# Re-timed moves in a fused convolution and expert kernel: a later mix, second moments in one piece, half of each unit's rows written later, and first products over two bank sets

**Trace summary.** How to read it: one execution, slowest core, us unless ns; L and a number is a source line. 1 busy time by engine, 2 the same in 40 slices (tenths; PEclk the granted TensorE clock), 3 DMA queues, 4 the chain that set the end, 5 groups by cost and what they waited for, 6 DMA issues and landing times.

```text
span 1107.2 us, 30073 instructions
## 1 busy us (share of the span) xinstructions
PE 948.2 (86%) x11582; PEld 833.7 (75%) x11582; DVE 496.8 (45%) x1629; ACT 564.2 (51%) x1174; POOL 434.4 (39%) x473
## 2 busy tenths in 40 slices
PE   2568778889899896999869998799979998689998
PEld 1457667778788786888868888688878887568677
DVE  6111231333464464543646455464454546444355
ACT  4434424446675653656547665466554454454331
POOL 4000010560117563275643756247560566500261
PEclk9577765686999995998979988699966999599999
DMA  6546954453828364383654848456564533311112
GB/s 153 131 91 140 295 113 108 99 145 77 191 54 226 97 158 128 90 225 92 151 135 111 214 102 187 104 117 180 126 135 105 137 101 87 83 40 36 33 47 63
DMA packets 172844, 135.79 MB, mean 123 GB/s; under 512 B 63830, under 2 KB 159350, under 8 KB 172256
## 3 DMA queue, kind: packets, MB, share of 16 engines
q1 hardware_dynamic: 158930, 110.46, 40.5%
q0 software_dynamic: 12288, 22.04, 7.8%
q10 hardware_dynamic: 1486, 1.38, 0.5%
HBM read 85.59 MB, written 48.23 MB: 121 GB/s over the span
## 4 chain that ended last, share of the span: by engine, by line
PE 32%; issue 5%; DMA 5%; DVE 5%; ACT 3%; POOL 3%; DVEq 1%; ACTq 0%; POOLq 0%
PE kg L1294 5%; PE kg L1439 4%; PE e L1328 4%; PE hy L1398 4%; PE hy L1408 4%; DMA got<-yrows,pos 3%; PE back L1454 3%; PE e L1454 3%; PE back L1340 1%; PE hy L1389 1%; PE misc L1361 1%; DVEq L1109 1%; POOL xrows L632 1%; ACT kb L734 1%; ACT tn L749 1%
## 5 line engine op out<-in xcount | busy, mean ns | idle before, releaser
L734 ACT ACTIVATE kb<-kg 112x896 f32<-112x896 f32 x224 | 205.6, 918 | 187.9 <-PE kg L1294 186.8
L1294 PE MATMUL kg<-rT,wk 98*112 98x112 f32 x1792 | 269.8, 315 | 33.4 <-ACT kb L734 26.0
L632 POOL DMA_INDIRECT xrows<-tn,pos x192 | 189.2, 986 | 248.2 <-DVE pos L1089 119.8
L1294 PEld LDWEIGHTS kg<-rT,wk 98*112 98x112 f32 x1792 | 233.9, 207 | 59.8 <-ACT kb L734 40.0
L652 POOL DMA_INDIRECT got<-yrows,pos x192 | 184.7, 962 | 195.4 <-issue 136.3
L1328 PE MATMUL e<-kb,win 112*32 112x64 f32 x6272 | 199.4, 290 | 16.5 <-DMA gate_bias<-in_L_ffn_gate_b_dram 7.9
L785 ACT ACTIVATE hT<-hy,staged 128x128 f32<-128x128 f32 x420 | 131.1, 366 | 138.1 <-PE hy L1398 135.1
L1328 PEld LDWEIGHTS e<-kb,win 112*32 112x32 f32 x6272 | 169.1, 129 | 37.8 <-issue 18.6
L1110 DVE COPY staged<-table 128x642 f32 x210 | 106.9, 509 | 161.1 <-DVE yo L1119 150.9
L1398 PE MATMUL hy<-xT,staged 128*128 128x128 f32 x840 | 147.9, 303 | 1.6 <-issue 1.3
L1408 PE MATMUL hy<-staged,hT 128*128 128x128 f32 x840 | 142.3, 296 | 3.7 <-ACT hT L785 2.3
(11 more groups left out here) (140 smaller groups left out, 868.7 us busy)
## 6 DMA issues: line engine op xcount, KB each, us to landing
win<-xpad SPq DMA_DIRECT2D x56, 784.0 KB
xin<-xrows SPq DMA_DIRECT2D x48, 256.0 KB
yrows<-yo SPq DMA_DIRECT2D x48, 256.0 KB
t_row<-in_x_dram SPq DMA_DIRECT2D x64, 112.0 KB
xpad<-xs SPq DMA_DIRECT2D x240, 28.0 KB
out_dram<-t_row SPq DMA_DIRECT2D x56, 112.0 KB
xs<-in_x_dram SPq DMA_DIRECT2D x48, 112.0 KB
xrows<-tn SPq DMA_DIRECT2D x4, 896.0 KB, 15.7
```

Of the source, the lines that this page charges most:

```text
L632: pool.indirect_dma_start(xrows[n % 2], bass.IndirectOffsetOnAxis(ap=pos[n % 2][:, i:i + 1], axis=0), tn[:, c * C:(c + 1) * C], None) \
L734: act.activation(kb[:, lo:lo + 8 * PATCHES].rearrange("p (h k) -> p h k", h=2), kg[0:WIN, :].rearrange("p (h k) -> p h k", h=2)[:, :, 0:4 ...
L1294: mm = pe.matmul(kg_bank[j % 2][0:WIN, i * PATCHES:(i + 1) * PATCHES], wk[:, at:at + WIN], r[:, :, :, b4 + i], start=True, stop=True, skip ...
```

**Starting point.**

| what | value |
|---|---|
| time, median of 3 (lowest to highest) | 1095.94 us (1092.79 to 1105.02) |
| profiled execution | 1109.32 us, span 1107.2 us, mean granted clock 0.863 |
| TensorE busy, matmul / weight load | 948.2 us (86%) / 833.7 us |
| ScalarE busy | 564.2 us (51%) |
| VectorE busy | 496.8 us (45%) |
| GpSimd busy | 434.4 us (39%) |
| DMA moved | 135.79 MB, mean 123 GB/s |

**Task.**

```python
x = x + conv(ln_c(x))                 # position-dependent 7x7 filters, 16 channel groups
t = to_tokens(x)                      # 4 x 3136 tokens of 128
t = t + ffn(ln_t(t))                  # 8 experts, hidden 256, the best 2 of each token

# conv:
r = relu(batchnorm(x @ w_reduce))                   # 32 channels
kgen = (r @ w_span + b_span)                        # 16 x 49 filter values of each position
out = einsum('bhwgk,bhwkgc->bhwgc', kgen, patches)  # 7x7 patches of the padded x

# ffn:
probs = softmax(x @ gate_w + gate_b); top2
acc = sum over experts of weight * (gelu(x @ w1 + b1) @ w2 + b2)
```

**Modification.**

- The mix runs four beats behind its gather instead of three; the scatters are spread over beats 10 to 32 instead of 10 to 34, the gathers over 43 to 62 instead of 43 to 61.
- Each half's second moments are computed in one beat (52 and 56) instead of two (52 and 53, 56 and 57).
- The two channel halves of a unit's padded rows are written at different beats, the second one later; ahead of the loop, the borders of the second half, its rows and the first `t_row` load change places.
- In the first quad, odd pairs of filter values go to two other banks, and VectorE copies them; ScalarE copies the even ones.
- TensorE's wait for the gate's weights and bias moves from ahead of the loop to the first gate.
- Output stores and `t_row` loads of a stage are issued one beat later.

```diff
@@ -57,8 +57,8 @@
     START = 40
     VISITS = (0, 1, 2, 4, 6, 8, 10, 12, 14)
     PAIRS = (NT + 1) // 2
-    SCATTER = (10, 35)
-    GATHER = (43, 62)
+    SCATTER = (10, 33)
+    GATHER = (43, 63)
 
     def part(m, count, total):
 
@@ -94,7 +94,7 @@
             return (n + 1, 0) if n + 1 < LAST else None
         return (n, i // 2 + 1) if i % 2 == 0 and i // 2 + 1 < PAIRS else None
 
-    MIX_LAG = 3
+    MIX_LAG = 4
 
     def rows_moved(o, span):
 
...
@@ -515,22 +516,25 @@
             load_window(0, 0, 0)
             load_window(0, 0, 1)
             put_xn(2, (0,))
+            zero_borders(sp, 1)
             load_window(0, 0, 2)
             load_window(0, 0, 3)
+            put_xn(0, (1,))
+            put_xn(1, (1,))
             load_t(0)
+            put_xn(2, (1,))
             sp.dma_start(gate_sb[:, :], gate_w).then_inc(const_loaded, 16)
             sp.dma_start(gate_bias[:, :], gate_b.partition_broadcast(T)).then_inc(const_loaded, 16)
-            zero_borders(sp, 1)
-            for u in range(3):
-                put_xn(u, (1,))
 
             for beat in range(BEATS * (NC + 1)):
                 n, o = divmod(beat, BEATS)
                 if n < NC:
                     if o == 0:
                         load_window(n, 1, 0)
-                    if o == 8 and 2 * n + 3 < UNITS:
-                        put_xn(2 * n + 3)
+                    if o == (8 if n else 23) and 2 * n + 3 < UNITS:
+                        put_xn(2 * n + 3, (0,))
+                    if o == 29 and 2 * n + 3 < UNITS:
+                        put_xn(2 * n + 3, (1,))
                     if o in (18, 20, 22):
                         load_window(n, 1, (o - 16) // 2)
                     if o == 21 and 2 * n + 4 < UNITS:
@@ -542,7 +546,9 @@
                     if n == 0 and o == 27:
                         zero_rows()
                     if o == 45 and 2 * n + 4 < UNITS:
-                        put_xn(2 * n + 4)
+                        put_xn(2 * n + 4, (0,))
+                    if o == 57 and 2 * n + 4 < UNITS:
+                        put_xn(2 * n + 4, (1,))
                     if o == 39 and 2 * n + 5 < UNITS:
                         load_x(2 * n + 5)
                     if o in (50, 52, 54) and n + 1 < NC:
@@ -558,9 +564,9 @@
                         store_rows(m, i // 4 - 1)
                     if i == SLOTS - 1:
                         store_rows(m, GROUPS - 1)
-                if o == 2 and 0 <= n - 3 < NC:
+                if o == 3 and 0 <= n - 3 < NC:
                     store_out(n - 3)
-                if o == 3 and 0 < n < NC:
+                if o == 4 and 0 < n < NC:
                     load_t(n)
                 if n == NC and o == 0:
                     sp.wait_ge(blocks_zero, 1)
@@ -821,7 +827,7 @@
             take_xnT(3)
             features(2)
             features(3)
-            for p in range(8):
+            for p in range(0, 8, 2):
                 take_kernels(0, p)
             for beat in range(BEATS * (NC + 1)):
                 n, o = divmod(beat, BEATS)
@@ -915,6 +921,14 @@
                                         group_mask[:, turn:turn + 4].unsqueeze(2).to_broadcast([128, 4, T]),
                                         ALU.mult).then_inc(conv_ready, 1)
 
+            def take_kernels(p):
+
+                dve.wait_ge(kg_done, 2 * p + 2)
+                for h in range(2):
+                    lo = ((p // 2) * POS + 8 * (p % 2) + 4 * h) * PATCHES
+                    ins = dve.tensor_copy(kb[:, lo:lo + 4 * PATCHES], hy_bank[h][0:WIN, 0:4 * PATCHES])
+                ins.then_inc(kb_dve, 1)
+
             def add_back(Q, hf):
                 n, q = divmod(Q, QUADS)
                 dve.wait_ge(back_done, 4 * Q + (2 * hf + 2 if q else 4))
@@ -1183,6 +1197,8 @@
             feat_lo(2)
             feat_lo(3)
             moments1(3)
+            for p in range(1, 8, 2):
+                take_kernels(p)
 
             for beat in range(BEATS * (NC + 1)):
                 n, o = divmod(beat, BEATS)
@@ -1208,10 +1224,8 @@
                         moments1(2 * n + 4, (o - 26,))
                     if o in (45, 46) and 2 * n + 5 < UNITS:
                         moments1(2 * n + 5, (o - 45,))
-                    if o in (52, 53):
-                        moments2(2 * n, (o - 52,))
-                    if o in (56, 57):
-                        moments2(2 * n + 1, (o - 56,))
+                    if o in (52, 56):
+                        moments2(2 * n + (o - 52) // 4, (0, 1))
                     if o == 62:
                         logits(2 * n)
                 if 0 <= n - 1 < NC:
@@ -1286,12 +1300,15 @@
                 g, a, b4 = 4 * q + j // 4, (j // 2) % 2, 4 * (j % 2)
                 if j == 0 and q == 0:
                     pe.wait_ge(feat_ready, 4 * n + 4)
-                if j % 2 == 0 and pair:
-                    pe.wait_ge(kb_act, pair)
+                if j % 2 == 0 and Q:
+                    pe.wait_ge(kb_act, pair - 4)
+                elif j % 2 == 0 and pair >= 2:
+                    pe.wait_ge(kb_dve if pair % 2 else kb_act, pair // 2)
+                to = hy_bank[j % 2] if Q == 0 and pair % 2 else kg_bank[j % 2]
                 r = rT[n % 2][:, :].rearrange("p (u r k b) -> p u r k b", u=2, r=2, b=8)[:, :, a, :, :]
                 for i in range(4):
                     at = g * IMG + 57 - 8 * (b4 + i) - a
-                    mm = pe.matmul(kg_bank[j % 2][0:WIN, i * PATCHES:(i + 1) * PATCHES], wk[:, at:at + WIN],
+                    mm = pe.matmul(to[0:WIN, i * PATCHES:(i + 1) * PATCHES], wk[:, at:at + WIN],
                                    r[:, :, :, b4 + i], start=True, stop=True, skip_group_check=True)
                 mm.then_inc(kg_done, 1)
 
@@ -1300,7 +1317,9 @@
                 Q, s = divmod(t, STRIPS)
                 q = Q % QUADS
                 if s == 0:
-                    pe.wait_ge(kb_act, 8 * (Q + 1))
+                    pe.wait_ge(kb_act, 8 * (Q + 1) - 4)
+                    if Q == 0:
+                        pe.wait_ge(kb_dve, 4)
                 k = window_no(n, q // 2, s)
                 if q % 2 == 0:
                     pe.wait_ge(win_loaded[k % WSLOTS], 16 * (k // WSLOTS + 1))
@@ -1355,6 +1374,8 @@
 
             def gate(n, g):
                 k = 4 * n + g
+                if k == 0:
+                    pe.wait_ge(const_loaded, 16 * 3)
                 pe.wait_ge(tnT_ready, k + 1)
                 for i in range(4):
                     at = 448 + ((g % 2) * 4 + i) * E
...
@@ -1482,7 +1503,6 @@
             pe.wait_ge(wk_step, 6)
             for j in range(16):
                 kernels(0, j)
-            pe.wait_ge(const_loaded, 16 * 3)
 
             for beat in range(BEATS * (NC + 1)):
                 n, o = divmod(beat, BEATS)
```

More of the change, by code:

```diff
@@ L262, in metaformer_kernel @@
         kb_act = sem("kb_act")
+        kb_dve = sem("kb_dve")
         main_done = sem("main_done")
@@ L1436, in dense_first @@
                 else:
-                    pe.wait_ge(kb_act, 8 * QUADS * NC)
+                    pe.wait_ge(kb_act, 8 * QUADS * NC - 4)
                 for f in range(2):
```

**Outcome.** Faster: a run takes 4.0% less time than it did.

The changed kernel took 1056.88 us (median of 4 runs, 1050.4 to 1062.94), the kernel before 1100.48 us beside it (4 runs): ratio 0.9601, 95% interval 0.9501 to 0.9701, or 43.6 us less by the medians. The 25 us were counted down from the 1095.94 us of the earlier three runs; from that base 39 us were won.

The account below looks back on a forecast made before the run. TensorE, busy 86% of the span, was taken to set the end. Terms of 12 us at the start, 12 at the stage ends and 1 for xin made 25 us, giving 1071 us, range 1056 to 1087.

Parts of the forecast that it names:

- The start: Ahead of the loop: TensorE's stands behind filter pairs and for the gate's bias go, 14 to 15 us, counted 12.
- give-back: First t_row load, behind two sets of row writes in SyncE's queue: first add can't move up by the whole amount.
- The row writes: Later row writes and stores: claimed to be off TensorE's path, with no term in the sum.
- The end of each stage: TensorE's wait to turn normed tokens: later mix and undivided moments take 2 to 3 us off each stage, some 12 us.
- The scatters: TensorE's 7.2 us of waits for xin: scatters ending two beats sooner take 1 to 2 us off, 1 in the sum.
- The way to slower: Eight slots, four-beat lag: gathers wait for mixes, second norms and logits 3 to 4 us later per stage; 1108 us; slower 0.05.
- a higher clock: Ahead of the loop: some more gain if the granted clock rises once TensorE no longer pauses; no size given.

**Why the prediction was right in direction and short in size.**

The change took 43.6 us off (ratio 0.9601, 0.9501 to 0.9701) where 25 us were forecast. The cause is not one: three groups of edits of like size were measured by themselves. With the scatters ended two beats sooner, and nothing else, the kernel took 0.9885 of its time (12.6 us less); with the mix a beat later and the second moments in one piece 0.9845 (17 us, interval 10 to 24); with the part ahead of the loop and the row writes in halves 0.989 (12 us). Their product is 0.9625, inside the interval of the whole. Tried one by one, the part ahead of the loop (0.9968), the later mix, gathers and stores with the earlier scatters (0.9828), the moments (0.9987) and the row writes (0.9952) multiply to 0.974 only, some 29 us. So some of these seem to need each other, though with their intervals combined the difference is not quite clear of the noise.

That the time fell into the stated range is in part luck: the sum was 18 us short, and the median lies 0.9 us inside the lower end.

**The start: 12 us forecast.** TensorE stood 1.01 us behind each of seven pairs of filter products and 7.91 us for the gate's bias; both were to go, 14 to 15 us, less a give-back. The first filters were indeed applied at 49.69 us instead of 64.91. But the 7.91 us were that execution's: in the five other traces with this wait it was 5.1 to 5.9 us, and the first filters came at 61.9 to 62.9 us there, so 12 to 13 us were won. The give-back at the first `t_row` load came too (VectorE stood 8.66 us there). What the forecast did not see is the rest of the first stage. With the start changed alone VectorE waited 28.0 us for the next units' `x`, whose loads stand in SyncE's queue behind 28 row writes and behind the experts' tables; TensorE stood up to 9.43 us behind it, and the kernel gained only 0.3% (interval 0.9922 to 1.0013). With the row writes in halves as well, that wait was 20.9 us, stage 1 began 7.1 us sooner still and the kernel gained 1.1%, 12 us. So 12 us was too much for the start, and that the two together gave it is luck: the forecast put the row writes at nothing.

**The row writes: called off TensorE's path.** This step failed. Taking only this part out of the changed kernel gave 1067.26 us against 1056.88; alone it gave 0.5% (0.9901 to 1.0002). In both cases the last quads of stages 2 to 5 differed by 5 us in sum (a stage is four quads, cut here where the first filters of each are applied, and stages are counted from 0). It is true that TensorE never waited for the windows that these rows feed. But in one piece the writes hold the queue in which SyncE issues other loads, 14.70 us at one stage's end, and in the first stage the load of `x` stands behind them. How they lengthen the last quads stays open: TensorE's waits for the expert inputs `xin`, which are loaded through the same queue, were no shorter with the halves alone (8.0 us instead of 7.2), while VectorE's waits for gathered rows were (42.5 instead of 51.1 us). Whether the queue or the transfers themselves count was not tried. The size, some 5 to 14 us, is loosely known.

**The end of each stage: 12 us forecast, 17 measured.** The forecast was that TensorE's turning of the third group of normed tokens waits until VectorE has read the logits, and that VectorE is held up by mixes that wait for gathers. That order holds: TensorE turns the third group 0.4 us after VectorE begins to read the logits, in the changed kernel as well. In stage 4, whose rows were read, this came 35.9 us behind the start of the last quad instead of 40.7. VectorE's waits for gathered rows fell from 51.1 to 26.3 us with the later mix and the undivided moments alone. TensorE's wait was forecast to shrink by 2 to 3 us a stage; in all it did not (31.7 us, 31.5 before), since TensorE comes there sooner too: in stage 4 it arrived 30.7 us behind the start of the last quad instead of 32.6. Of the last quads' 17.3 us in the changed kernel, the later mix and gathers (with the earlier scatters, which alone made none of it) made 8.4, the row writes 5.0 and the moments 4.0 when each was changed alone; these sum to 17.4.

**The scatters: 1 to 2 us forecast, 12.6 measured.** This is the term that was sized worst. It was priced by TensorE's wait for `xin`, 7.2 us in all, of which 6 went with this edit alone. The rest is in the third quads. In those of stages 2 to 4 the sum fell from 95.9 to 86.3 us with this edit alone, and 6.5 of the 9.6 us are less busy time for the same matmuls: the granted clock was 0.89 to 0.91 before, and 1.00, 1.00 and 0.93 with the edit. In one of them a wait of 2.15 us for `xin` was followed, some 11 us later, by eight products that took 1.75 us where they had taken 1.02; the granted clock there was 0.50, the lower of the clock's two levels, 1.2 instead of 2.4 GHz. Of the thirty third quads of these stages in all ten traces, the ten with a wait of 1.8 to 4.9 us for `xin` all had a clock of 0.81 to 0.95, and none of the ten is in a kernel with the earlier scatters. But nine of the other twenty had 0.89 to 0.94 with next to no such wait. So a short wait and a slower stretch go together here, and what else brings the clock down is not shown. The Trainium skill's page "TensorE: Matmul & The Clock Gate", section "HAM oscillation — how this bites in real kernels", tells of a kernel in which waits for DMA left the work behind them at the low clock. The ten quads with the wait (0.81 to 0.95) agree in kind, and the nine without it (0.89 to 0.94) show that here it is not the only way.

**The way to slower** that was named, gathers held back by mixes for want of slots, did not come: GpSimd's waits for a mix ahead of a gather were 31.2 us in all, 32.6 before. The last gather of stage 4 starts 41.0 us behind the start of its last quad, and 42.2 us before.

**The clock in the sum.** 23.8 of the 50.9 us between the two profiled executions are the same matmuls in less time, at a mean granted clock of 0.895 instead of 0.863. The forecast said that a higher clock might add some at the start and priced it nowhere.

**What to carry to other kernels.**

Price a wait on TensorE by the whole stretch behind it, not by its own length alone: look up the granted clock of the stretches with and without such a wait, since the slower stretch can cost more than the wait. Before calling a transfer off the path, see what else stands behind it in the queue of the engine that issues it: an early start is only worth what the loads of the next stage can follow. A price taken from one trace (here the 7.91 us) can be that execution's own. Parts that are too small to tell from the spread of the runs can still be read in the trace, in windows cut at the same instruction of each stage, if kernels that leave those windows alone agree on them.

**What the hardware showed beyond that.**

The spread between executions of one kernel is over 1% here (1089.12 to 1109.18 us for the kernel before in one series), and the profiled executions show different stretches at the lower clock from one kernel to the next: the first quad of stage 3 took 34.9 us before, 30.6 us with only the moments undivided, and 35.1 us with only the mix, gathers, scatters and stores re-timed. Single stretches of a few us are thus no evidence for a part. Sums over four stages are better, and how much better differs: the last quads of stages 2 to 5 took 174.5, 175.0 and 176.1 us in three kernels whose mixes, moments and row writes in the loop are the same, the third quads of stages 1 to 4 119.4 to 128.3 us in the six kernels with the same scatters. The timed ratios decide.
